# An extra first pass over a zeroed buffer in the TensorE loop of a pairwise-interaction kernel, in place of a peeled first turn

**Trace summary.** One profiled execution on the slowest core, in us unless ns is written; L12 is line 12 of the kernel. 1 busy time (PEld: TensorE's weight loads), 2 busy tenths in 40 slices (PEclk: granted clock), 3 DMA queues, 4 the chain that ended last, 5 costly groups with the idle time before them and its releaser, 6 DMA issues.

```text
span 1166.4 us, 81616 instructions
## 1 busy us (share of the span) xinstructions
PE 763.7 (65%) x36096; PEld 723.1 (62%) x36096; DVE 366.6 (31%) x513; ACT 343.6 (29%) x641; POOL 498.8 (43%) x3334
## 2 busy tenths in 40 slices
PE   4477777667666676666666766766666666666670
PEld 4466676656665666566656666666666666665660
DVE  1133333333323332323232333323333233323330
ACT  2133333323322332233223322322233223322330
POOL 1255555444444444444444434444454344444441
PEclk8799999998999989999999999989999899999996
DMA  9989999999999999999999999999999999999953
GB/s 388 419 334 409 415 420 418 425 425 422 422 419 422 425 420 424 423 424 420 423 420 412 410 401 408 404 402 410 413 405 397 410 401 412 402 405 402 405 230 148
DMA packets 41018, 466.44 MB, mean 400 GB/s; under 512 B 6144, under 2 KB 6144, under 8 KB 8192
## 3 DMA queue, kind: packets, MB, share of 16 engines
q1 hardware_dynamic: 36864, 457.52, 94.9%
q0 software_dynamic: 4096, 8.40, 2.0%
HBM read 226.49 MB, written 247.79 MB: 407 GB/s over the span
## 4 chain that ended last, share of the span: by engine, by line
DMA 55%; PE 16%; SPq 14%; issue 5%; POOL 4%; ACT 2%; DVE 1%; POOLq 0%; DVEq 0%
DMA row_buf<-sparse_dram 55%; SPq L108 11%; PE turned_ps L141 9%; PE gram_ps L154 7%; POOL row_buf L243 4%; SPq L104 3%; ACT emb_t L216 2%; DVE gram_rows L191 1%; POOL out_dram L245 0%; SPq L107 0%; POOLq L245 0%; POOLq L240 0%; POOLq L53 0%; SPq L103 0%; DVEq L189 0%
## 5 line engine op out<-in xcount | busy, mean ns | idle before, releaser
L243 POOL COPY row_buf<-gram_rows 128x25 f32<-128x25 f32 (+24 forms) x3200 | 438.9, 194 | 641.8 <-DVE gram_rows L191 641.8
L141 PE MATMUL turned_ps<-ident,row_buf 128*128 128x128 f32 x3328 | 456.2, 302 | 221.4 <-DMA row_buf<-sparse_dram 196.4
L216 ACT COPY emb_t<-turned_ps 128x384 f32<-128x384 f32 (+1 forms) x640 | 342.3, 552 | 791.9 <-PE turned_ps L141 782.8
L141 PEld LDWEIGHTS turned_ps<-ident,row_buf 128*128 128x128 f32 x3328 | 425.9, 157 | 234.2 <-issue 234.2
L154 PEld LDWEIGHTS gram_ps<-emb_t 128*32 128x32 f32 x32768 | 297.3, 109 | 182.0 <-issue 181.8
L154 PE MATMUL gram_ps<-emb_t 128*32 128x25 f32 x32768 | 307.5, 192 | 154.2 <-ACT emb_t L216 134.8
L185 DVE COPY emb_t<-turned_ps 128x384 f32<-128x384 f32 (+1 forms) x384 | 235.7, 635 | 331.1 <-PE turned_ps L141 319.2
L191 DVE STREAM_TRANSPOSE gram_rows<-gram_ps 128x800 f32<-128x800 f32 x128 | 130.2, 1017 | 441.2 <-PE gram_ps L154 441.2
L245 POOL DMA_DIRECT2D out_dram<-dense_dram x128 | 67.2, 525 | 2.0 <-issue 2.0
L216 ACT ACT_TABLE_LOAD x1 | 1.3, 1283 | 1.1 <-PEq L262 1.1
L202 DVE MEMSET emb_t<- 128x768 f32 x1 | 0.7, 698 | 1.5 <-PEq L262 1.5
## 6 DMA issues: line engine op xcount, KB each, us to landing
out_dram<-row_buf SPq DMA_DIRECT2D x128, 1826.5 KB, 45.5
row_buf<-sparse_dram SPq DMA_DIRECT2D x128, 1664.0 KB, 45.6
out_dram<-dense_dram POOLq DMA_DIRECT2D x128, 64.0 KB
```

Source lines behind the costliest of these rows:

```text
L141: last = nc.tensor.transpose(at, row_buf[:, u, f * D:(f + 1) * D], ident[:, :])
L216: nc.scalar.copy(dst, src).then_inc(gathered[c % TBANKS], 1)
L243: last = nc.gpsimd.tensor_copy(row_buf[:, u, at:at + NL - f], gram_rows[u % 2][:, f, f + 1:NF])
```

**Timings so far.**

- median of 3 runs: 1167.35 us (1167.08 to 1171.14)
- profiled execution: 1167.95 us, span 1166.4 us
- DMA moved: 466.44 MB, mean 400 GB/s
- share of DMA queue q1 (loads and stores of rows): 94.9% of 16 engines
- instruction queue q14: 53 packets, 0.43 MB
- TensorE matmul / weight load busy: 65% / 62%
- GpSimd, VectorE, ScalarE busy: 43%, 31%, 29%

**Computes.**

```python
# sparse (16384, 3328) f32, dense (16384, 128) f32; 26 features of 128
emb = sparse_features.reshape(B, 26, 128)
gram = jnp.einsum('bfd,bgd->bfg', emb, emb)
interactions = gram[:, _IU, _JU]           # the 325 pairs f < g
return jnp.concatenate([sparse_features, interactions, dense_features], axis=1)
```

**Change tried.** TensorE's loop takes over the peeled `turn(0)`: a pass is now `products(t - 1)` and then `turn(t)`, and one pass more runs behind the last. The first pass forms products of `emb_t` before anything was gathered into it; VectorE zeroes all of `emb_t` for it (4096 elements in each partition, in two halves, where before it zeroed the 768 of the padding), and TensorE waits for this before it starts, as does GpSimd with the identity matrix. Nobody reads those first products; the counts of `gram_done` and `gram_read` are raised by one tile.

```diff
             per_group = SLOTS // QUARTET
+            pe.wait_ge(zeroed, 3)
             pe.wait_ge(ident_ready, 1)
-            turn(0, 0)
             with pe.Fori(0, groups) as g:
                 with pe.Fori(0, per_group) as b:
-                    with pe.If(g * per_group + b < tiles // QUARTET):
+                    with pe.If(g * per_group + b < tiles // QUARTET + 1):
                         with pe.Fori(0, QUARTET) as s:
-                            products(g * SLOTS + b * QUARTET + s)
-
-                            for hi in range(per_group):
-                                with pe.If(b == hi):
-                                    for lo in range(QUARTET):
-                                        u = hi * QUARTET + lo + 1
-                                        with pe.If(s == lo):
-                                            if lo < QUARTET - 1:
-                                                turn(g, u)
-                                            else:
-                                                with pe.If(g * per_group + b < tiles // QUARTET - 1):
-                                                    turn(g + u // SLOTS, u % SLOTS)
+                            step = g * SLOTS + b * QUARTET + s
+                            with pe.If(step < tiles + 1):
+                                products(step - 1)
+
+                            with pe.If(g * per_group + b < tiles // QUARTET):
+                                for hi in range(per_group):
+                                    with pe.If(b == hi):
+                                        for lo in range(QUARTET):
+                                            with pe.If(s == lo):
+                                                turn(g, hi * QUARTET + lo)
...
-                pe.wait_ge(gram_read, START + tile)
+                pe.wait_ge(gram_read, START + tile + 1)
...
-                dve.wait_ge(gram_done, (g * SLOTS + u + 1) * HALVES)
+                dve.wait_ge(gram_done, (g * SLOTS + u + 2) * HALVES)
...
-            dve.sem_inc(gram_read, START)
+            dve.sem_inc(gram_read, START + 1)
...
-            nc.vector.memset(emb_t[:, :, :, NF:], 0.0).then_inc(zeroed, 1)
-            dve.wait_ge(zeroed, 1)
+            for i in range(2):
+                nc.vector.memset(emb_t[:, i * HALF:(i + 1) * HALF], 0.0).then_inc(zeroed, 1)
+            dve.wait_ge(zeroed, 2)
...
-            pool.wait_ge(zeroed, 2)
+            pool.wait_ge(zeroed, 3)
...
-                pool.wait_ge(gram_read, START + g * SLOTS + u + 1)
+                pool.wait_ge(gram_read, START + g * SLOTS + u + 2)
```

More of the change, by code:

```diff
@@ L11 @@
 NQUAD = P // QUAD
+HALF = QUAD // 2
 SLOTS = 12
```

**Effect.** About level: a run takes 0.18% more time than it did.

Median 1169.92 us (1168.75 to 1174.47, 20 runs) against 1168.07 us for the kernel before (1166.52 to 1171.14, 20 runs): ratio 1.0018, 95% interval 1.0011 to 1.0024. That is 1.85 us slower. The profiled execution of the changed kernel took 1171.98 us, 2 us above its median, so not all of the 4.0 us between the two profiled spans is the change.

A forecast was written before the change was run, and what follows sets the result against it. The DMA engines were taken as the bound from 80 us, so only the start could act: products(1) at 42.6 us against 40.34 gave +2 us, a shorter fetch about -3 us. Forecast 1168 us, 1162 to 1174.

The forecast's parts named there:

- A compare more in each pass costs nothing there: TensorE's loop from 80 us on: DMA engines are full, TensorE has matmuls in 126 of 180 us; cost nothing.
- this hole: DMA starvation of 4.65 us between 65 and 80 us; its length follows TensorE's first six tiles, changes reach the end.
- The two stalls of the start: TensorE's start before the change: 5.14 us inside the first products, 14.05 us ahead of the second; taken for first-time code fetches.
- The sum: TensorE's start after the change: terms from 6 us on put products(1) at 42.6 us against 40.34, +2 us.
- the second stall: Behind turn(0) after the change: TensorE passes the untouched code of the other turns, taken as 14.1 us.
- the prediction's other case: At the start: the code fetch is shorter while few loads are queued, making about -3 us.
- The next turn: Term at TensorE's start, the turn behind the first products, put at 4.7 us.
- the empty products: First pass, products before anything is gathered: start near 6 us after zeroing of about 3.7 us, 2.4 us without stall.
- The strongest way to the other side: At the start: early fetch stalls 14 us, products(1) slips 11 us, the hole grows as much, 1178 us; no separate chance.
- The early stall: The first code-fetch stall, expected inside the empty products: 5.1 us in the sum, 14 us in the worst case.

**Why the prediction was right, and where its reasons were wrong.**

The main cause of the 1.85 us (ratio 1.0018, interval 1.0011 to 1.0024) is that a pass of TensorE's loop is 0.33 us longer, 7.81 us against 7.48 in tiles 6 to 22, most of it by the change's register compares. This matters although a tile takes the DMA engines about 8.95 us, because one DMA engine of 16 lags, sets the end, and is slower (9.8 us a tile) until TensorE has caught up with it, which means until TensorE first waits for a load. Catching up moved from 218 to 229 us, and between loads 24 and 28 the slow engine lost 2.3 us in one trace of the changed kernel and 2.0 us in another. The same two compares, put into the kernel before with its start as it was, made the pass 7.68 us and cost 2.15 us (1170.37 us against 1168.22, ratio 1.0013, 1.0003 to 1.0023); there the slow engine was 2.1 us late by load 12 already, since the first passes are longer too, and lost 2.7 us more by load 36. One compare more with a satisfied wait, from tile 12 on, took 1173.95 us against 1167.34 (ratio 1.0055, 1.0042 to 1.0068), two took 1174.12 (ratio 1.0060, 1.0046 to 1.0074). So compares in the pass cost time here. The way back is not shown: with the compares taken out of the changed kernel the pass came down to 7.62 us only, and the time (ratio 1.0009, 0.9999 to 1.0019) decides nothing. About 0.2 of the 0.33 us are shown to be the compares', and the rest is unexplained.

- The forecast was 1168 us in 1162 to 1174, with a chance of 0.70 on "same"; 1169.92 us came. Right, but partly by luck. By its own reasoning the 2.1 us that the start gained would have reached the end and made about 1166 us; they did not, and the pass, whose cost it put at nothing, took about as much. The range of 6 us either way is wide enough for both errors.
- "A compare more in each pass costs nothing there", since the DMA engines are full and TensorE has slack: this step failed. The change's own two compares cost 2.15 us in the kernel before, and one or two from tile 12 on 6.6 and 6.8 us. The slack is real only from about 220 us on, where the pass is 8.94 us before and 8.95 after; ahead of that TensorE runs at its own pace, and the slow engine's pace changed, in every trace that the DMA engines bound, within a few loads of the time at which this ends.
- The DMA engines starve for 4.65 us between 65 and 80 us, and what this hole shrinks or grows by reaches the end: failed. The hole shrank to 2.55 us, and 15 of the 16 parts of load 12 were in 3.0 us earlier, but the last part landed at 90.45 us against 90.63. The hole is a mean over 16 engines, and 15 of them have time to spare; the end belongs to the one that has not.
- The two stalls of the start are code that comes for the first time, behind the loads: held, as far as the trace shows. Each stall has at least one 16 KB packet of the instruction queue in it. The sum put products(1) at 42.6 us; it came at 38.27. The term most mis-sized is the second stall, taken over as 14.1 us and 8.96 us in fact, with four packets fetched instead of five; the prediction's other case, a shorter fetch and 3 us less, came close to the 2.07 us measured. The next turn was taken at 4.7 us and took 3.05, at a granted clock of 1.00 (2.4 GHz, 34 to 38 us), after the products that ran from 29.56 us on. Against that the empty products started at 7.62 us, not 6, and took 3.9 us without their stall, not 2.4.
- The strongest way to the other side, an early fetch of 14 us that makes the time 1178 us: did not come. The early stall was 4.09 us.
- What stays open: why one or two compares from tile 12 on cost 6.6 and 6.8 us, where the change costs 1.85 us with about the same pass. The change's start lets GpSimd pack tile 4 2.8 us earlier (68.7 us against 71.5), and TensorE then catches up at 229 us instead of 257. But the kernel before with the change's two compares, which packs tile 4 only at 73.2 us, caught up at 231 us and cost no more than 2.15 us, so this lead is not shown to be the reason. A sum by the time of catching up allowed 0.9 to 3.9 parts in a thousand for the two kernels with late compares, which cost 5.5 and 6.0.
- Open too: why the slow engine is slower while TensorE runs at its own pace. Spare products beside the last stores made that engine take 21.1 us for four stores instead of 17.8, so TensorE's work may slow it; through what, no run shows. It is not that GpSimd issues the copies of the dense rows: with SyncE issuing them the slow engine took 9.84 us a tile between loads 12 and 20, against 9.77. With the changed pass cut to 7.62 us TensorE caught up at 181 us and the slow engine was 1.4 us ahead at load 36, which agrees with the account; but that kernel's spare products at the end slowed the last stores, and its time did not show it. The granted clock is no rival: over the span it was 0.932 to 0.943 in the changed kernel and 0.920 to 0.931 in the kernel before on the same chip.

**What to carry to other kernels.**

A mean DMA share of 1.0 or a hole in it says little about the end when one DMA engine lags: look at the last windows of the span (a share of 1/16 there is one engine) and at when the last part of a transfer lands, and count gains and losses on that engine alone. Slack of an engine holds for a stretch and not for the kernel: find the time at which it starts to wait for the resource that bounds, and ask what runs differently before that time. Code that is run for the first time behind a burst of loads can cost more than the work it holds (stalls of 4 to 14 us here), so a shorter program can start faster even when it does more.

**What the runs showed of the hardware that was not expected.**

- One DMA engine of 16 fell behind the others by up to 36 us in the traces of the kernels that the DMA engines bound and that keep GpSimd's copies (load 80 before: first part at 677.1 us, 14 parts by 680.1, last at 710.8), and a second one by about 17 us there. The Trainium skill, "DMA: Bandwidth & Descriptors", section "Latency and other measured facts", says that two of the 16 engines are usually slower, and names contention from the descriptor rings of GpSimd's transfers as its best guess at the cause, not a certain one. The trace agrees on two of 16, though it does not number them. With GpSimd's copies moved to SyncE the lag of the slowest grew to 21.8 us by load 36, against 20.4 with them, so here that cause is not needed for it.
- The lagging engine has two paces. In the eight traces that the DMA engines bound and that keep GpSimd's copies its part of a load came every 9.7 to 9.9 us from load 12 to 20 and every 8.9 to 9.0 us from load 28 to 64, and the change came about when TensorE first waited for a load, at 181 us in the earliest and 258 us in the latest.
- A register compare is not free on TensorE's sequencer: seven of them, six with a satisfied wait inside, lengthened the gap from products to turn by 2.30 us, 0.33 us each; one with a satisfied wait lengthened it by 0.37 us and two by 0.50 us (tiles 12 to 21).
